# Causal and latent attention in duos of heads, with the second scores laid keys on partitions

### What is the reference?

```python
# sublayers 1 to 3: windowed self attention (16 heads of 8), cross attention to the context,
# routed light/heavy attention (8 heads of 64)
...
# sublayer 4, "causal": 16 heads of 64, frames of 32 tokens
xn = (x - mean) / sqrt(var + 1e-5) * g + b
q, k, v = split(xn @ w_qkv, 3)
dots = einsum('bhqd,bhkd->bhqk', q, k) * 64 ** -0.5
dots = where(frame[q] >= frame[k], dots, -inf)            # 512 x 512 per head
out = einsum('bhqk,bhkd->bhqd', softmax(dots), v)
x = layernorm(x + out @ w_out + b_out)
# sublayer 5, "latent": 16 heads of 64, queries from x, keys and values from [context, x]
lat, ctx = layer_norm(x), layer_norm(ctx_1024)
q = lat @ Wq;  k, v = split(concat([ctx, lat]) @ Wkv, 2)
dots = einsum('bhid,bhjd->bhij', q, k) * 64 ** -0.5       # 512 x 666 per head
out = einsum('bhij,bhjd->bhid', softmax(dots), v)
x = layernorm(x + out @ Wout)
# sublayer 6: router, 8 experts (top 2) and a shared one
```

### What does the change do?

The two stages leave the list of heads and get a list of duos (two heads, on partitions 0 to 63 and 64 to 127 of one projected tile). A duo is scored in float32 with queries on partitions, each head on its own 64 rows of the array, only to find the row maxima. These are split in two bfloat16 parts and spread by four matmuls into a tile with queries along the columns. Then the scores are computed again with keys on partitions, and the maxima are added by one bfloat16 matmul per head and item, over all 128 rows of the array with a one-hot weight. ScalarE takes the exponential straight into the layout that the value sums read. GpSimd adds the exponentials of the key tiles, two matmuls with ones give the denominators on all 64 partitions of a head, VectorE inverts them and GpSimd scales the output. Transposes, their copies and the scaling of the probabilities go, as does the float16 splitting of the latent stage. PSUM is a ring of three pairs of banks. At the border from heavy to causal TensorE waits until all lanes are drained. The output projection of the two stages now yields the transposed result for all tokens, which is turned back by four transposes. The core of the diff (removed bodies, norms, values, and the plumbing of buffers and semaphores are cut):

```diff
-    causal = [(P, k * P, S, [(t * P, t, k * P, P) for t in range(k, T)]) for k in range(T)]
-    yield Attention("causal", H16, 2, range(H16), [(t + 1) * P for t in range(T)], causal,
-                    [(k, k, P, 0, t[2] - t[1], t[1]) for k, t in enumerate(causal)])
-    lat = [(k * P, P) for k in range(T)] + [(S + k0, n) for k0, n in CT]
-    lat_tiles = [(n, 0, S, [(t * P, t, k0, n) for t in range(T)]) for k0, n in lat]
-    yield Attention("latent", H16, 2, range(H16), [S + C] * T, lat_tiles,
-                    [(k, k, t[0], 0, S, 0) for k, t in enumerate(lat_tiles)], score_banks=2)
...
+class Wide:
+
+
+
+    def __init__(self, name, score_packs, peaks, dot_packs):
+        self.name, self.H, self.nq = name, H16, T
+        self.score_packs, self.peaks, self.dot_packs = score_packs, peaks, dot_packs
+        self.columns = [0]
+        for pack in dot_packs:
+            self.columns.append(self.columns[-1] + sum(q1 - q0 for _, _, q0, q1 in pack))
+
+
+def wide_shapes():
+    yield Wide("causal", [[(0, 0, 0, P), (1, P, 0, 2 * P)], [(2, 0, 0, 3 * P)], [(3, 0, 0, S)]],
+               [[(0, 0, 1, 0, P), (0, 1, 1, P, 2 * P)], [(0, 2, 1, 0, 3 * P)], [(0, 3, 1, 0, S)]],
+               [[(0, 0, 0, S)], [(1, 0, P, S), (3, 3 * P, 3 * P, S)], [(2, 0, 2 * P, S)]])
+    yield Wide("latent", [[(t, 0, 0, S)] for t in range(T)] + [[(t, 0, S, S + C), (t + 1, C, S, S + C)] for t in (0, 2)],
+               [[(0, t, 1, 0, S)] for t in range(T)] + [[(2, t, 2, 0, C)] for t in (0, 2)],
+               [[(k, 0, 0, S)] for k in range(6)])
 
 
 class Narrow:
...
                     order.append(("descend", light, 1))
                 for k in [t] if t < slots - 1 else range(t, T + 2):
                     order += between.get((g, k), [])
+        duos = [(st, j, p) for st in (causal, latent) for j in range(J) for p in range(H16 // 2)]
+        first_duo = {(st.name, j): 8 * (J * (st is latent) + j) for st in (causal, latent) for j in range(J)}
+        across = []
+
+        def across_put(w, at, *what):
+            across.append((span * w + at, what))
+
+        across_put(-1, 0.0, "duo project", causal, 0, 0)
+        for n, (st, j, p) in enumerate(duos):
+            items = len(st.score_packs)
+            for k in range(items):
+                across_put(n, span * k / items, "duo score", st, n, k)
+            across_put(n, span - 0.1, "duo peaks", st, n)
+            if n + 1 < len(duos):
+                across_put(n, 5.2, "duo project", duos[n + 1][0], n + 1, 0)
+                if duos[n + 1][0] is latent:
+                    across_put(n, 7.1, "duo project", latent, n + 1, 1)
+            across_put(n + 1, 1.4, "duo crest", st, n)
+            first, apart, lag = (2.8, 3.1, 3.6) if st is causal else (2.4, 1.6, 2.3)
+            if n + 1 == len(duos):
+                first, apart, lag = 2.4, 0.5, 0.6
+            for k in range(items):
+                across_put(n + 1, first + k * apart, "duo dots", st, n, k)
+                across_put(n + 1, first + k * apart + lag, "duo sum", st, n, k)
+            last = span + first + (items - 1) * apart + lag
+            across_put(n, last + 0.4, "take duo", st, n)
+            across_put(n, last + 1.7, "den", st, n)
+            across_put(n, last + 1.8, "settle", st, n)
+        for st in (causal, latent):
+            for j in range(J):
+                n = first_duo[st.name, j]
...
+                    def slot2(*item):
+
+                        at = ring2[item[0], item[1].name, *item[2:]]
+                        if at >= RING:
+                            kind = ring2_before[at - RING]
+                            pe.wait_ge({"score": duo_peaked, "dots": duo_exp, "keep": kept, "add": added}[kind], ring2_before[:at - RING + 1].count(kind))
+                        return [bank[2 * (at % RING) + h] for h in range(2)]
...
+                    def duo_project(st, n, piece):
+                        _, j, p = duos[n]
+                        weights_loaded(st)
+                        if (st.name, j) == ("causal", 0):
+                            wait_drained(("causal", "xn_t", 0))
+                        else:
+                            pe.wait_ge(kept, nth["normal", st.name, j])
+                        banks = slot2("duo project", st, n, piece)
+                        if piece:
+                            pe.matmul(banks[0][:, 0:C], k_weight(st, p), cn_t[j][:, :], start=True, stop=True).then_inc(keep_filled, 1)
+                            return
+                        pe.matmul(banks[0][:, :], q_weight(st, p), xn_t[j][:, :], start=True, stop=True)
+                        pe.matmul(banks[1][:, :], k_weight(st, p), xn_t[j][:, :], start=True, stop=True).then_inc(keep_filled, 1)
...
+                    def duo_score(st, n, item):
+                        _, j, p = duos[n]
+                        if item == 0:
+                            pe.wait_ge(kept, nth["duo project", st.name, n, int(st is latent)])
+                        banks = slot2("duo score", st, n, item)
+                        q, keys = q_duo[:, n % 3, :], k_duo[:, n % 3, :]
+                        for e, (t, c0, k0, k1) in enumerate(st.score_packs[item]):
+                            for h in range(2):
+                                own = slice(64 * h, 64 * h + 64)
+                                mm = pe.matmul(banks[h][:, c0:c0 + k1 - k0], q[own, t * P:(t + 1) * P], keys[own, k0:k1],
+                                               start=(e == 0), stop=True, skip_group_check=True)
+                        if st is causal:
+                            for t, c0, k0, k1 in st.score_packs[item]:
+                                for h in range(2):
+                                    mm = pe.matmul(banks[h][:, c0 + t * P:c0 + (t + 1) * P], ident_bf[:, :], m_frame[:, :], start=False, stop=True, skip_group_check=True)
+                        mm.then_inc(duo_scored, 1)
+
+                    def duo_crest(st, n):
+                        pe.wait_ge(duo_split, n + 1)
+                        bk = fill(misc, ("duo crest", n))
+                        for t in range(T):
+                            mm = pe.matmul(bk[:, t * P:(t + 1) * P], peaks_x[:, t, :, :].rearrange("p r n -> p (r n)"), ident_bf[:, :], start=True, stop=True)
+                        mm.then_inc(misc.ready, 1)
+
+                    def duo_dots(st, n, item):
+                        if item == 0:
+                            pe.wait_ge(misc.free, misc.at["duo crest", n])
+                        banks = slot2("duo dots", st, n, item)
+                        q, keys = q_duo[:, n % 3, :], k_duo[:, n % 3, :]
+                        for e, (k, c0, q0, q1) in enumerate(st.dot_packs[item]):
+                            k1 = min((k + 1) * P, S + C)
+                            for h in range(2):
+                                own = slice(64 * h, 64 * h + 64)
+                                pe.matmul(banks[h][0:k1 - k * P, c0:c0 + q1 - q0], keys[own, k * P:k1], q[own, q0:q1],
+                                          start=(e == 0), stop=True, skip_group_check=True)
+                            for h in range(2):
+                                mm = pe.matmul(banks[h][0:k1 - k * P, c0:c0 + q1 - q0], ones_of[:, 2 * h, 0:k1 - k * P], crests2[:, n % 2, q0:q1],
+                                               start=False, stop=True, skip_group_check=True)
+                        if st is causal:
+                            for k, c0, q0, q1 in st.dot_packs[item]:
+                                for h in range(2):
+                                    mm = pe.matmul(banks[h][:, c0:c0 + P], m_frame[:, :], ident_bf[:, :], start=False, stop=True, skip_group_check=True)
+                        mm.then_inc(duo_dotted, 1)
+
+                    def duo_sum(st, n, item):
+                        _, j, p = duos[n]
+                        c = p // 4
+                        if item == 0:
+                            pe.wait_ge(duo_taken, n)
+                            if (st.name, j) == ("causal", 0):
+                                wait_drained(("causal", "v", 0, 0))
+                                wait_drained(("causal", "v", 0, 1))
+                            else:
+                                pe.wait_ge(kept, nth["duo value", st.name, j, c, 1 if st is causal else 2])
+                        pe.wait_ge(duo_exp, duo_dots_done(n, item))
+                        for e, (k, c0, q0, q1) in enumerate(st.dot_packs[item]):
+                            rows_ = min(P, S + C - k * P)
+                            at = st.columns[item] + c0
+                            for h in range(2):
+                                mm = pe.matmul(sums_bank[64 * h:64 * h + 64, q0:q1], v_wide[0:rows_, k, P * p + 64 * h:P * p + 64 * h + 64], dense[n % 2][0:rows_, h, at:at + q1 - q0],
+                                               start=(item == 0 and e == 0), stop=True, skip_group_check=True)
+                        if item == len(st.dot_packs) - 1:
```

(192 more changed lines are left out.)

250 lines of the change are left out of this document (142 added, 108 removed).

### What does the profiler show before the change?

How to read it: one execution, slowest core, us unless ns; L and a number is a source line. 1 busy time by engine, 2 the same in 40 slices (tenths; PEclk the granted TensorE clock), 3 DMA queues, 4 the chain that set the end, 5 groups by cost and what they waited for, 6 DMA issues and landing times.

```text
span 2364.0 us, 33921 instructions
## 1 busy us (share of the span) xinstructions
PE 2040.7 (86%) x11516; PEld 1056.8 (45%) x11532; DVE 1377.4 (58%) x3749; ACT 1094.8 (46%) x2500; POOL 573.8 (24%) x1029
## 2 busy tenths in 40 slices
PE   7887677999989899889889877779999898988998
PEld 2333444545444444446522334445454444444465
DVE  5654874555556665665445547735555566656654
ACT  2554434454545654652134544344545456546421
POOL 2320311232322322320023203212323233223200
PEclk6999779999999999999957998799999999999999
DMA  3000000100001000000030000001000010000000
GB/s 107 1 1 1 1 1 1 43 1 1 1 15 40 1 1 1 1 1 1 9 108 1 1 1 1 1 1 43 1 1 1 8 47 1 1 1 1 1 1 9
DMA packets 24411, 27.05 MB, mean 11 GB/s; under 512 B 2885, under 2 KB 20398, under 8 KB 23726
## 3 DMA queue, kind: packets, MB, share of 16 engines
q1 hardware_dynamic: 24238, 24.83, 3.4%
HBM read 23.77 MB, written 1.05 MB: 11 GB/s over the span
## 4 chain that ended last, share of the span: by engine, by line
PE 30%; DVE 8%; issue 6%; ACT 5%; POOL 1%; POOLq 0%; DVEq 0%; ACTq 0%
PE psum L1076 6%; PE psum L1051 4%; PE psum L1038 3%; DVE negmax L1611 2%; PE psum L969 2%; PE psum L1119 2%; PE psum L941 1%; PE psum L1035 1%; PE psum L1002 1%; PE psum L1168 1%; DVE kp L1603 1%; ACT kp L1336 1%; DVE route L1662 1%; ACT probs L1360 1%; PE psum L978 1%
## 5 line engine op out<-in xcount | busy, mean ns | idle before, releaser
L1868 POOL TENSOR_SCALAR probs<-probs,rden 128x666 f32<-128x666 f32 (+4 forms) x672 | 431.3, 642 | 1149.3 <-DVE rden L1624 1144.9
L1360 ACT ACTIVATE probs<-psum,negmax 128x666 f32<-128x666 f32 (+4 forms) x672 | 405.2, 604 | 648.4 <-DVE negmax L1611 646.4
L1611 DVE TENSOR_REDUCE negmax<-psum 128x1 f32<-128x666 f32 (+4 forms) x672 | 391.3, 583 | 217.8 <-PE psum L1040 97.0
L1051 PE MATMUL psum<-ident,probs 128*128 128x128 f32 (+1 forms) x2368 | 353.0, 282 | 115.2 <-ACT probs_t L1369 45.4
L1076 PE MATMUL psum<-probs_t,v_arena 128*64 128x512 f32 (+4 forms) x1664 | 334.0, 503 | 45.7 <-ACT probs_t L1369 31.6
L1051 PEld LDWEIGHTS psum<-ident,probs 128*128 128x128 f32 (+1 forms) x2368 | 250.0, 137 | 254.8 <-issue 173.1
L1619 DVE COPY probs_t<-psum 128x512 f32<-128x512 f32 (+2 forms) x320 | 193.4, 604 | 172.1 <-PE psum L1051 172.1
L1038 PE MATMUL psum<-kp,qx 128*128 128x128 f32 (+3 forms) x832 | 267.8, 415 | 15.4 <-ACT probs L1360 13.1
L1369 ACT ACTIVATE probs_t<-psum 128x512 f32<-128x512 f32 (+4 forms) x384 | 199.6, 520 | 80.6 <-PE psum L1051 74.9
L1551 DVE TENSOR_REDUCE peaks<-psum 128x4 f32<-128x616 f32 (+2 forms) x160 | 150.5, 947 | 122.0 <-PE psum L890 62.6
L1035 PE MATMUL psum<-kp,qx 128*128 128x512 f16 (+1 forms) x1024 | 188.0, 307 | 2.9 <-ACT probs L1360 2.9
(11 more groups left out here) (253 smaller groups left out, 2669.3 us busy)
## 6 DMA issues: line engine op xcount, KB each, us to landing
w_b<-in_w_e SPq DMA_DIRECT2D x4, 1024.0 KB, 7.6
w_b<-in_w_qkv SPq DMA_DIRECT2D x2, 1536.0 KB, 9.5
w_a<-in_w_kv SPq DMA_DIRECT2D x2, 1024.0 KB, 5.9
x_t<-in_x_t SPq DMA_DIRECT2D x4, 256.0 KB, 3.3
x<-in_x SPq DMA_DIRECT2D x4, 256.0 KB
w_a<-in_w_kvl SPq DMA_DIRECT2D x2, 512.0 KB, 4.5
w_b<-in_w_o SPq DMA_DIRECT2D x2, 512.0 KB, 10.3
w_a<-in_w_ql SPq DMA_DIRECT2D x2, 512.0 KB, 3.7
```

The lines of the kernel that those rows point to most:

```text
L1051: mm = pe.transpose(bk[0:n, c:c + P], probs_of(st, ug, t)[:, k0:k0 + n], ident[:, :])
L1360: act.activation(probs_of(st, ug, st.tile(t)), score_slot(st, n)[:, 0:w], ACT.Exp, bias=negmax[:, ug % 2, t:t + 1], accum_out=den[:, ug % ...
L1611: dve.tensor_reduce(negmax[:, ug % 2, t:t + 1], score_slot(st, n)[:, 0:st.keys[st.tile(t)]], AXX, ALU.max, negate=True).then_inc(max_ready ...
L1868: pool.tensor_scalar(pr, pr, rden[:, ug % 2, t:t + 1], 1.0, ALU.mult, ALU.mult).then_inc(probs_ready.sem, 1)
```

### What were the times without the change?

| what | value |
|---|---|
| measured, median of 3 | 2371.72 us |
| profiled execution | 2365.56 us, span 2364.0 us |
| TensorE matmul busy | 2040.7 us (86%), 11516 records |
| VectorE busy | 1377.4 us (58%) |
| ScalarE busy | 1094.8 us (46%) |
| GpSimd busy | 573.8 us (24%) |
| mean granted clock of TensorE | 0.937 |

### Faster or slower?

The edit cost 5.7% of the run time.

The kernel with the change takes 2505.26 us (median of 4 runs, 2495.79 to 2535.68) against 2369.31 us of the kernel before measured beside it. The ratio is 1.0567, with a 95% interval of 1.0477 to 1.0656: slower, where 2320 us was forecast and 2470 us was the upper end of the range. The run of 2535.68 us had a lower granted clock (0.923) than the other three and is left out of the ratio.

The account below looks back on a forecast made before the run. TensorE was taken to bound both changed attention stages, its work hardly changing; 2372 us less 70 us of waits plus 20 us at the border gave 2322, called 2320 us, range 2190 to 2470; faster 0.58, within half a per cent 0.10, slower 0.32.

Parts of the forecast that it names:

- TensorE's work hardly changes: Both changed attention stages: added and removed TensorE work cancel, at +0.3 us a latent and -0.3 us a causal duo.
- Net +0.3 us a duo: Latent duo on TensorE: transposes, float16 half-scores and doubled projections removed; float32 scores twice, maxima, spreading and denominators added.
- Net -0.3 us: Causal duo on TensorE: 3.0 us transposes and 5.2 us scores removed; 5.0 scores, 1.1 maxima, 1.4 spreading and denominators, 0.4 masks added.
- the removed work: Latent duo: 48 transposes at 0.152 us (7.3 us), 16 float16 half-scores (7.2 us), about 1.3 us of doubled projections.
- Added work: Latent duo: scores 6.0 us, second scores 6.1, maxima 12 x 0.22 = 2.6, spreading of maxima and denominators 1.4.
- Float32 halves of 64 rows running together: Scores of two heads in separate 64-row halves run together, a pair costing 1.01 us.
- the case without any overlap: Float32 64-row halves do not overlap at all: near 2700 us; slower in any way had chance 0.32.
- The adverse case of 2440 us: Halves overlap poorly, or 64/128-row changes drain the array: 0.12 us each adds 115 us; slower in any way 0.32.
- The waits: TensorE's waits in the two stages: half of 136 us goes, -70 us, as the chain loses three links and sums lag.
- The border: New border where every lane must drain: +20 us for emptied pipelines.

### Why was the prediction wrong?

- **The main cause.** TensorE's matmul work in the two stages rose from 598 to 694 us a pass, twice in the program, and TensorE was the bound before and after (90% and 99% busy in the latent stage). The 132 us of transposes were replaced by 147 us of second scores plus 71 us of matmuls that add the maxima, and denominators and the spreading of the maxima brought 40 us more; cheaper first scores and projections gave back 25 and 15 us. The weight of this work was shown by two runs: with the maxima not added, the kernel took 2359.67 us, no different from before (ratio 0.9990, 0.9959 to 1.0021); with them added twice it took 2622.99 us.
- **The step that failed: that TensorE's work hardly changes.** The prediction weighed the work added to TensorE against the work removed and got "Net +0.3 us a duo" for latent and "Net -0.3 us" for causal: "The two cancel." From start to next start the timeline gives +4.5 us a latent duo (374 to 446 us over 16 duos) and +1.5 us a causal one (224 to 248 us). In the latent stage the largest part of the miss is the removed work, which was priced too high, as busy time over count: a transpose at 0.152 us, and the scores of a head and tile at 2 x 0.449 = 0.90 us. Busy time of a group includes the tail of its last matmul, during which the next group already runs (the group of eight transposes at 853.55 us is busy for 1.09 us, and the next one starts after 0.93). The count over the whole program also took in the transposes of the routed stage, which come in groups of two; in the latent stage alone busy time over count is 93.0/650 = 0.143 us. From start to next start a transpose and a tile's scores take 0.12 and 0.66 us. With 48 transposes and 8 such tiles, 14.5 us of removed work were really about 11.2. So the statement ahead of the prediction that busy time over count is the pace does not hold for short groups that alternate. A run of the old kernel with each latent transpose issued twice bears out the transposes' part: 1536 more made it 106 us longer, and with the waits that they filled they were some 160 us of work, 0.10 us each, where 0.152 would make 233 us. The price of the float16 scores rests on the timeline alone.
- **Added work was priced a little low.** The maxima cost 0.53 us for two matmuls of 512 columns, not 2 x 0.22: they run on 128 rows between 64-row matmuls, and the changes cost 0.13 us a pair, some 41 us in all, by the difference between leaving the maxima out (150 us less) and adding them twice (109 us more). The Trainium skill, TensorEngine Tiling (Array Packing), under Tiling Modes, says that changing the tiling mode, not just the tile, drains TensorE; the runs agree that such a change costs time, with that number. In the causal stage the two scorings took 93 us over 16 duos, 5.8 us a duo instead of 5.0, since short blocks of columns do not run at the rate of the 512-column pair: 128 columns of a pair took 0.43 us, where a quarter of the 512-column pair's 1.07 is 0.27.
- **Float32 halves of 64 rows running together: right.** The prediction took a pair of such matmuls, one for each head, to run at the same time. A pair took 1.07 us where 1.01 was assumed, 0.97 us without a mode change behind it; one alone on 128 rows takes 0.96. The Trainium skill, TensorEngine Tiling (Array Packing), under Tiling Modes, says that different tiles can load weights and execute matmuls in parallel; the trace agrees, with that pair. So the case without any overlap, near 2700 us, did not come about. The adverse case of 2440 us named the mode changes, with 115 us from an assumed 0.12 us for each of 960 changes; at the 320 pairs of maxima, each with a change there and back, 41 us were found, and the other changes were not measured. The measured 2505 us lies beyond that case all the same, above all because the removed work was overpriced, which no rival of the prediction named.
- **The waits: right in size.** 70 us less were forecast; the trace has 63.1 us of them a pass before and 27.8 after, 71 us less over two passes. That half of the waits would go was a guess, and no run separates the shorter chain from the later sums as its cause. It does not rescue a change that adds 190 us to the engine that was already 90% busy. What the other engines do is nearly without effect: with most of GpSimd's additions left out and the reciprocal replaced by a copy, the kernel still took 2500.85 us.
- **The border** between the heavy and the causal stage, where TensorE waits until all lanes are drained, cost less than the 20 us set for it: outside the two stages the profiled program grew by 7 us in all (1044 to 1050 us), and the waits at both stages' ends are within the 27.8 us a pass above, some 7 us of them at the end of the latent stage.
- **Given back by one edit.** With the maxima over each head's own 64 rows, two at a time, the kernel took 2414.13 us: 91 us less, somewhat over half of it columns and the rest mode changes, and still 2.2% slower than before (1.6 to 2.7%). By its timeline the second scores (129 us a pass), the maxima (40 us) and the spreading and denominators (40 us) still outweigh the 132 us of transposes and the cheaper first scores and projections. Whether a cheaper form of the second scoring would win was not tried.

### What carries over to other kernels?

Price matmuls by start to next start in the timeline, never by busy time over count: where groups of short matmuls alternate, busy time counts the pipeline's tail once per group, and here it overrated the removed work of a latent duo by some 30% (14.5 against 11.2 us). When the engine that bounds a stage is 90% busy, at most 10% can come from its waits; computing scores twice to save transposes must first be even in that engine's own columns. A small addition by matmul that needs only half of the array's rows is better put on the same row groups as its neighbours, so that two run at once and no mode change is paid ahead of it: here that took the kernel from 2505 to 2414 us.

### What did the runs show of the hardware?

- A float32 transpose of 128 x 128 costs 0.11 to 0.12 us in a run of them, while a float32 matmul of 512 columns on 128 rows costs 0.96 us, so a transpose is no dearer than recomputing a block of two heads in float32: in a 512-column pair 128 columns are 0.27 us (1.07/4), alone they are 0.43 us (four records at 0.107 us), against 0.24 us for two transposes.
- Going from 64-row float32 to 128-row bfloat16 matmuls and back cost 0.13 to 0.16 us, from the kernels without the maxima and with them twice.
- Two float32 matmuls of 512 columns on 64 rows each took 0.97 us together, as much as one on 128 rows (0.96 us).
- VectorE's reciprocal over 128 x 512 from PSUM took 3354 ns, a copy of the same shape 687 ns.
- GpSimd's addition of 128 x 1024 took 2345 ns, and 2341 ns on 26 partitions (medians), but 1803 ns at 128 x 768: here the time went by the columns, not by the partitions.
